# Scaling gathered rows by their weights on ScalarE, row by row, in place of one VectorE multiplication for 13 rows

### What does this kernel compute?

```
for i in range(N_LAYERS):                      # N_LAYERS = 3
    msg = x[src] * edge_atten                  # one weight per edge
    agg = segment_sum(msg, dst, num_segments=n)
    h = agg + x
    h = h @ W1[i] + b1[i]
    mu, var = mean(h, axis=0), var(h, axis=0)
    h = (h - mu) * rsqrt(var + 1e-5) * gamma[i] + beta[i]
    h = relu(h)
    h = h @ W2[i] + b2[i]
    x = relu(h)
```

### Which lines change?

The multiplication `weigh_slot` goes from VectorE's part of the sum layers. ScalarE scales the 13 rows of a slot instead, each with one ACTIVATE (function Copy, the weight as the scale of each partition), right after the weight copies of a chunk of two tiles, three chunks before the chunk in which the slot is first folded (slot 0: two chunks before the block's end, for the next block; for a layer's first block, ahead of everything). It waits there for the slot's gathers. The other path of the kernel, for general graphs, keeps `weigh_slot` and isn't run here.

```diff
@@ ScalarE
+                def weigh_rows(turn, slot):
+                    u, s = divmod(slot, SLOTS)
+                    sc.wait_ge(gathered[k][s], turn * (32 * SLOT_STEPS) + 16 * SLOT_STEPS * (u + 1))
+                    sc.wait_ge(weight_staged, turn * 4 + ((k - MAX_PASSES) * 2 * LIST_TURNS + 2 * u + s // 2 + 1))
+                    for i in range(SLOT_STEPS):
+                        j = s * SLOT_STEPS + i
+                        last = sc.activation(rows[:, s, i, :], rows[:, s, i, :], ACT.Copy, scale=weight_st[:, j:j + 1])
+                    last.then_inc(weighted, 1)
+
+                def weigh_at(slot):
+                    first = next(hi for hi in range(NT) if steps_by(hi + 1) > slot * SLOT_STEPS)
+                    return max(0, first // CHUNK_TILES - 3)
...
                         if k >= MAX_PASSES:
                             for hi in (2 * c, 2 * c + 1):
                                 copy_weights(turn, hi)
+                            for slot in range(1, LIST_SLOTS):
+                                if weigh_at(slot) == c:
+                                    weigh_rows(turn, slot)
+                            if c == CHUNKS - 2 and not last:
+                                weigh_rows(turn + 1, 0)
...
+                if k >= MAX_PASSES:
+                    weigh_rows(0, 0)
                 with sc.Fori(0, BLOCKS - 1) as turn:
                     support_block(turn, False)
@@ VectorE, fold_steps
-                    if k >= MAX_PASSES and (n + 2) % SLOT_STEPS == 0 and n + 2 < BLOCK_STEPS:
-                        u, s = divmod((n + 2) // SLOT_STEPS, SLOTS)
-                        weigh_slot(k, turn * 2 + u, s, LIST_TURNS)
@@ VectorE, sum_block
-                        if hi == 0:
-                            weigh_slot(k, turn * 2, 0, LIST_TURNS)
                         fold_steps(k, turn, hi)
```

### What does the profiler show before the change?

The page is one execution under the profiler, slowest core; times in us unless marked ns, Lnnn a source line. Parts: engine busy times, 40 slices in busy tenths (PEclk is TensorE's granted clock), DMA queues, the critical chain, the costliest instruction groups (busy, mean ns, idle before and its releaser), DMA issues.

```text
span 9994.2 us, 186417 instructions
## 1 busy us (share of the span) xinstructions
PE 6040.4 (60%) x57703; PEld 3664.1 (37%) x57703; DVE 8380.1 (84%) x16367; ACT 3431.5 (34%) x3765; POOL 6617.9 (66%) x5174
## 2 busy tenths in 40 slices
PE   1000551055566568888677777777777777777777
PEld 0000331033333334555444444444444444444444
DVE  7499992077777767878899999989999999999998
ACT  0000442066666640000233333333333334333333
POOL 2731777744444427777488788668888867888884
PEclk8555665588888889989899999999999999999999
DMA  4200222099999978888455555435555544555554
GB/s 138 59 22 1 20 20 57 20 309 309 314 315 316 311 235 182 217 197 195 145 132 136 134 134 134 132 110 136 135 134 135 133 112 126 136 132 136 132 135 116
DMA packets 756532, 1496.35 MB, mean 150 GB/s; under 512 B 305229, under 2 KB 318984, under 8 KB 754588
## 3 DMA queue, kind: packets, MB, share of 16 engines
q1 hardware_dynamic: 492441, 1030.82, 31.1%
q0 software_dynamic: 169648, 174.14, 17.1%
q10 hardware_dynamic: 93268, 277.07, 7.0%
HBM read 1159.71 MB, written 321.78 MB: 148 GB/s over the span
## 4 chain that ended last, share of the span: by engine, by line
DVE 34%; PE 21%; issue 18%; DMA 13%; POOL 10%; ACT 2%; DVEq 1%; SPq 0%; ACTq 0%; POOLq 0%
PE psum L1701 15%; DVE scr L1348 11%; DMA ring<-codes 9%; DVE scr L1339 9%; POOL weight_list L645 8%; DVE state L1267 5%; PE psum L1712 4%; DMA ring<-dense 3%; DVE ring L1292 2%; ACT ring L865 1%; DVE node L1148 1%; POOL rows L650 1%; POOL ring L637 1%; DMA ring<-in_dst,agg_t 1%; DVE node L1183 1%
## 5 line engine op out<-in xcount | busy, mean ns | idle before, releaser
L1701 PE MATMUL psum<-ring,parts 128*64 128x448 fp8e4 x41160 | 4688.8, 370 | 2639.4 <-DVE scr L1348 1264.1
L650 POOL DMA_INDIRECT rows<-table,idx_list x3640 | 4863.0, 1336 | 2027.7 <-issue 1070.7
L1701 PEld LDWEIGHTS psum<-ring,parts 128*64 128x64 bf16 x41160 | 2624.1, 113 | 4688.8 <-issue 3983.8
L880 ACT COPY scr<-psum 128x896 f32<-128x896 f32 x2058 | 1863.5, 906 | 2932.7 <-PE psum L1712 2838.0
L1348 DVE TENSOR_TENSOR scr<-psum,scr 128x896 f32<-128x896 f32 x2058 | 2216.7, 1077 | 158.8 <-ACT scr L880 145.0
L1339 DVE TENSOR_TENSOR scr<-scr 128x896 f32<-128x896 f32 x2016 | 2168.1, 1075 | 0.0
L1324 DVE TENSOR_TENSOR scr<-psum,scr 128x896 f32<-128x896 f32 x1344 | 1453.5, 1081 | 514.2 <-DMA ring<-codes 374.3
L865 ACT CAST ring<-ring 128x1792 fp8e4<-128x1792 bf16 x686 | 1122.1, 1683 | 927.6 <-DVE ring L1292 925.9
L1267 DVE SCALAR_TENSOR_TENSOR state<-state,same_st,rows 128x64 f32<-128x64 f32 x3640 | 1005.0, 276 | 439.4 <-DMA rows<-table,idx_list 405.9
L1712 PE MATMUL psum<-w_ring,w_pick 128*64 128x448 bf16 x8232 | 1197.2, 358 | 0.0
L645 POOL DMA_INDIRECT weight_list<-ell_w_d,scr x728 | 771.4, 1060 | 461.9 <-issue 244.5
(11 more groups left out here) (204 smaller groups left out, 2826.5 us busy)
## 6 DMA issues: line engine op xcount, KB each, us to landing
ring<-dense SPq DMA_DIRECT2D x1372, 448.0 KB
ring<-codes SPq DMA_DIRECT2D x686, 448.0 KB
dense<-ring ACTq DMA_DIRECT2D x343, 448.0 KB, 6.8
list_sums<-state ACTq DMA_DIRECT2D x280, 416.0 KB
rows<-table,idx_list POOLq DMA_INDIRECT x3640
w_ring<-codes SPq DMA_DIRECT2D x882, 24.5 KB
table<-node SPq DMA_DIRECT2D x60, 256.0 KB, 3.0
weight_list<-ell_w_d,scr POOLq DMA_INDIRECT x728
```

What stands on the lines that cost most here:

```text
L650: pool.indirect_dma_start(out=rows[:, s, i, :], out_offset=None, in_=table, in_offset=bass.IndirectOffsetOnAxis(ap=at, axis=0)).then_inc(g ...
L880: sc.copy(to.rearrange("p (h n) -> p h n", h=2), psum[:, at:at + 2, 0:HALF_BLOCK]).then_inc(w_copied, 1)
L1701: last = pe.matmul(bank[at + half][h * D:(h + 1) * D, 0:HALF_BLOCK], part[:, tile], of, start=n == 0, stop=n == 2)
```

### What were the times without the change?

| | before |
|---|---|
| median of 3 runs | 9924.82 us |
| profiled execution, its own time | 9996.05 us |
| span of that execution | 9994.2 us |
| TensorE busy | 6040.4 us (60%) |
| VectorE busy | 8380.1 us (84%) |
| ScalarE busy | 3431.5 us (34%) |
| GpSimd busy | 6617.9 us (66%) |
| gathers of rows, L650 | 3640, mean 1336 ns |
| chain that ended last, largest shares | VectorE 34%, TensorE 21%, issue 18%, DMA 13%, GpSimd 10%, ScalarE 2% |

### What was expected?

VectorE was taken to set the pace in the sum layers, about 2.19 us per tile. From 9925 us, minus 156 gain, plus 212 waits and 24 layer starts, came 10005 us; the prediction was 9995 us, between 9815 and 10140.

### Faster or slower?

Run time went up by 0.55%.

The changed kernel takes 9983.79 us (median, 9974.26 to 9991.04, 4 runs) against 9922.58 us before (9917.32 to 9950.34, 4 runs): a ratio of 1.0055, 95% interval 1.0035 to 1.0076. It is slower by about 61 us.

The account below looks back on a forecast made before the run.

Parts of the forecast that it names:

- The gain: VectorE in the sum layers: removing 168 multiplications of 1012 ns saves some 0.93 us a slot, 156 us in all.
- The price of a row: ScalarE, one scaling instruction of 64 columns: estimated at 0.335 us, 0.24 us from start to start, 3.1 us for a slot.
- The waits: VectorE waits for ScalarE's late copy: the remaining 1.3 us of each burst, 168 times, cost 212 us.
- The threshold: ScalarE between two copies: some 1.84 us of a burst are hidden, from 1.29 us idle, 0.44 us early copy and overlap.
- The start of a layer: ScalarE at each layer's start: slot 1's gathered rows are not there in time, about 8 us a layer, 24 us.
- The sum: Whole kernel: 9925 - 156 + 212 + 24 = 10005 us.
- The other side: ScalarE's rows take 0.14 us each, a burst of 1.8 us hides entirely, kernel about 9793 us; faster by over 0.3%: chance 0.32.

### Why was the prediction right?

**The main cause.** The kernel became slower (9922.58 to 9983.79 us) because the 13 scaled rows of a slot (one list of 13 gathered steps) stand in one burst of 3.21 us in the engine that must also deliver the weight copy for VectorE's next product. Between two copies ScalarE has 1.29 us, the copy was ready 0.44 us early, and the burst overlaps by about 0.1 us with the copy before it and with the one behind it: about 1.9 us of a burst are hidden. The rest makes VectorE, and TensorE behind it, 1.3 us late, once per slot, while the removed multiplication had cost VectorE only 0.935 us from its start to that of the next instruction. A burst of 13 like instructions, added alone to the kernel before, lengthened the sum layers by 205 us. With the same 2184 instructions of the change spread in threes and fours over four tiles, they took 4798 us, against 4960 us in the changed kernel and 4897 us before. It isn't the amount of work that was moved, but its grain.

The forecast was 9995 us, between 9815 and 10140, with a slower kernel as the likeliest outcome; 9983.79 us were measured, and the mechanism is the one that was forecast. Point by point:

- The gain was put at 168 x 0.93 = 156 us. On VectorE that is what the removal is worth: the multiplication held the next instruction up by 0.935 us, and the busy time fell by 141 us in the three layers (47 each). As a gain of the whole kernel it is a little too high: with no weighing at all the sum layers lost 138 us; GpSimd then had no waits for VectorE left, and VectorE waited 26.8 us for rows. In the changed kernel this does not show, since the stalls give GpSimd time (it waited 507 us for free slots between 4950 and 9800 us, 146 us before).
- The price of a row was the disputed term: 0.335 us for one, 0.24 us from start to start, 3.1 us for a burst, estimated from three ScalarE instructions of 128 columns with none, one and two per-partition operands; how it got from 128 columns to 64 is not worked out. Measured: 0.337 us and 0.24 us, so 13 x 0.24 = 3.1 us from start to start and 3.21 us to the end of the last. The trace agrees with what the Trainium skill, "ScalarE: Activation LUTs", section "What ACT_TABLE_LOAD costs", states: 186 ns + 0.833 ns a column with immediates, about 93 ns more for each pointer operand, and an overlap of about 93 ns. For 64 columns this gives an estimate of 332 ns with the weight and 239 ns without; the runs show 337 and 244 ns.
- The waits were put at 168 x 1.26, rounded to 1.3, = 212 us: a burst of 3.1 us of which 1.29 + 0.44 + 0.1 = 1.84 us are hidden. Behind a burst the product came 1.30 us late (1.21 us of idle time and 0.09 us of lost overlap); with two fold steps (the short VectorE additions of one gathered step) in the tile, 21 times, it was about 0.94 us. The threshold held: by the measured length, 3.21 us less 1.30 us, 2.50 us less 0.59 us with bursts of 10 rows, and 2.01 us less 0.1 us with a constant scale all leave 1.91 us hidden, which is the 1.84 us counted from start to start plus the second overlap. Bursts of 7 rows (1.78 us) left no wait.
- The start of a layer was put at 8 us, 24 us in all, with the rows of slot 1 not yet there when ScalarE asks for them. This step was too large and its reason wrong, and it mattered little to the sum. ScalarE waited for rows only at slot 0 (20.7 us, 3 times), where VectorE could already form its first product in the kernel before; what is lost is that the first two copies now stand behind the first burst. The fourth product of a layer begins 22.6, 16.4 and 16.6 us behind the end of its preparation, against 18.2, 11.7 and 11.6 us before: 4.4 to 5.0 us a layer, 14 us in all. The burst for slot 1 began 5 us after the slot's last gather had ended, in each layer; while VectorE stands still a gather takes 0.94 us and not the mean 1.34 us that the forecast used.
- The sum was 80 us, and the traces show 63 us. Product by product, the 165 tiles behind a burst inside the layers grew by 205 us (212 forecast for 168), the 165 tiles that had held a multiplication shrank by 163 us (156 forecast for 168), the starts cost 14 us (24 forecast), and the other tiles 7 us (nothing forecast). The first three were forecast 7, 7 and 10 us too dear for the change and the last 7 us too cheap, so the result doesn't rest on large errors that cancel. That the forecast was put at 9995 us, 10 us under its own sum, has no reason in it.
- The other side, rows at 0.14 us that hide entirely, was a fair rival: with a constant in place of the weight the rows stand 0.15 us apart, and the sum layers take 123 us less than before. It is the per-partition scale, 0.093 us in each of 13 rows, that turned the change from a gain into a loss.

### What carries over to other kernels?

Work that is moved to an idle engine must fit, piece by piece, into that engine's gap between two deliveries on the critical path, plus the slack of the buffers behind it; its share of busy time (34% here) says nothing of that. Cut it to the gap (here seven rows hid, ten did not) before you move it. Price small instructions from start to start, with every per-partition operand counted, and look which engine has the next smallest slack: here GpSimd, whose 146 us of waits for VectorE were gone with no weighing, with the rows spread, and with bursts of 7 and 6.

### What did the runs show that was not expected?

GpSimd's gathers depend on what VectorE does when they begin. In the regular pace one begins together with VectorE's addition and takes 1.89 us; beside the product alone, or while VectorE waits, it takes 0.94 us. First the kernel with spread rows, then the changed kernel:

```profile
5905.86 1.10 DVE L1361 TENSOR_TENSOR scr<-scr 128x896 f32<-128x896 f32 x1
5905.88 1.89 POOL L650 DMA_INDIRECT rows<-table,idx_list  x1 [0.30 <-issue]
...
5908.08 0.94 POOL L650 DMA_INDIRECT rows<-table,idx_list  x1 [0.30 <-issue]
```
```profile
5888.60 0.95 POOL L650 DMA_INDIRECT rows<-table,idx_list  x1 [0.30 <-issue]
5888.65 1.08 DVE L1357 TENSOR_TENSOR scr<-scr 128x896 f32<-128x896 f32 x1
...
5889.85 1.08 DVE L1366 TENSOR_TENSOR scr<-psum,scr 128x896 f32<-128x896 f32 x1
5889.86 0.94 POOL L650 DMA_INDIRECT rows<-table,idx_list  x1 [0.30 <-issue]
```

The gather at 5905.88 lasts until 5907.77, 0.81 us beyond the end of the addition, though VectorE has nothing but a fold step of 0.29 us in that time. The gathers of the three sum layers that begin 0.1 us or more inside an addition do the same: of 252 in the kernel before and 255 in the changed one all but six end 0.81 to 0.83 us after the addition, whether they began early in it (up to 1.79 us long) or late (down to 0.94 us). Those that begin up to 0.5 us before an addition, as the one at 5888.60, keep their time: 75 before and 177 after, none longer than 0.96 us. So the gather is held until the addition ends, and not slowed in proportion.

The trace is in keeping with the Trainium skill, "GPSIMD Engine Reference", section "1. Specifications", which says that the two engines share their SBUF interfaces and that VectorE instructions with two SBUF inputs contend. The addition is of that kind; the product reads one of its inputs from PSUM, and beside it alone 217 gathers of the changed kernel took 0.94 to 0.98 us. No run here changes the addition's operands, so that this is the reason is argued and not shown.

In an undisturbed stretch a gather and the 0.30 us before the next one take 2.19 us, exactly a tile, while a block needs 104 gathers in 98 tiles. The others must fall where VectorE pauses or does something else. So VectorE's stalls are partly a gift to GpSimd: its busy time in the three sum layers was 3551 us in the changed kernel, 3856 us before, and 3956 us with the rows spread. With the constant scale 0.1 us was enough: the product behind a burst is late by that much, the next gather begins just ahead of the addition (5116.65 and 5116.74) and takes 0.95 us, and GpSimd kept 231 us of waits for VectorE there. Whether GpSimd's missing slack is all of the 44 us by which the spread rows missed their forecast was not tested.
